# The order of TensorE's work over the last three tiles of a recommendation tower: one piece moved, four matmuls moved, two dropped

**Trace summary.** One profiled execution on the slowest core, in us unless ns is written; L12 is line 12 of the kernel. 1 busy time (PEld: TensorE's weight loads), 2 busy tenths in 40 slices (PEclk: granted clock), 3 DMA queues, 4 the chain that ended last, 5 costly groups with the idle time before them and its releaser, 6 DMA issues.

```text
span 356.3 us, 10710 instructions
## 1 busy us (share of the span) xinstructions
PE 343.9 (97%) x4408; PEld 335.3 (94%) x4408; DVE 240.2 (67%) x754; ACT 153.5 (43%) x223; POOL 249.0 (70%) x267
## 2 busy tenths in 40 slices
PE   6899989999999999999999999999999999999887
PEld 5699878999999999999999999999999999999887
DVE  3799998756857578557858668575785668773332
ACT  1256755445253543436362543535444363334300
POOL 6777777777777777777777777777777777777000
PEclk9899999999999999999999999999999999999999
DMA  6987966545545464457645465455754556442330
GB/s 189 289 276 241 252 156 125 133 102 131 104 106 115 132 124 113 84 113 134 127 104 114 115 125 108 98 116 120 136 112 91 109 131 112 105 97 57 70 69 1
DMA packets 76605, 44.88 MB, mean 126 GB/s; under 512 B 53246, under 2 KB 70510, under 8 KB 76557
## 3 DMA queue, kind: packets, MB, share of 16 engines
q1 hardware_dynamic: 66590, 26.86, 34.6%
q0 software_dynamic: 8320, 17.06, 20.0%
q10 hardware_dynamic: 1646, 0.29, 0.5%
HBM read 38.41 MB, written 5.76 MB: 124 GB/s over the span
## 4 chain that ended last, share of the span: by engine, by line
PE 85%; DVE 8%; DMA 3%; SPq 1%; issue 1%; ACT 1%
PE chosen_ps L605 19%; PE chosen_ps L607 18%; PE product L635 14%; PE layer_ps L649 11%; PE turned L618 8%; PE layer_ps L682 7%; DVE onehot L418 5%; PE layer_ps L643 4%; DMA gram<-in_tbl 3%; DVE table_lo L424 2%; PE layer_ps L687 1%; PE product L649 1%; PE chosen_ps L649 1%; SPq L287 1%; PE product L682 1%
## 5 line engine op out<-in xcount | busy, mean ns | idle before, releaser
L397 POOL DMA_INDIRECT rows<-in_tbl,ids x260 | 248.3, 955 | 80.4 <-issue 74.2
L418 DVE TENSOR_SCALAR onehot<-ids_spread,row_of 128x256 fp32r<-128x256 int32 x624 | 194.0, 380 | 5.8 <-DMA ids_spread<-in_ids_rows 5.1
L605 PE MATMUL chosen_ps<-onehot,table_hi 128*128 128x256 f32 x584 | 153.5, 298 | 0.3 <-DVE onehot L418 0.3
L607 PE MATMUL chosen_ps<-onehot,table_lo 128*128 128x256 f32 x584 | 144.1, 282 | 0.0
L605 PEld LDWEIGHTS chosen_ps<-onehot,table_hi 128*128 128x128 f32 x584 | 110.7, 190 | 1.5 <-DVE onehot L418 0.9
L607 PEld LDWEIGHTS chosen_ps<-onehot,table_lo 128*128 128x128 f32 x584 | 111.2, 190 | 0.0
L514 ACT COPY eT<-chosen_ps 128x256 f32<-128x256 f32 x78 | 49.9, 640 | 84.6 <-PE chosen_ps L607 78.1
L502 ACT COPY eT<-turned 128x512 f32<-128x512 f32 (+1 forms) x66 | 44.6, 676 | 58.5 <-PE turned L618 57.1
L635 PEld LDWEIGHTS product<-eT 128*54 128x54 f32 x2048 | 53.1, 130 | 4.8 <-issue 1.7
L635 PE MATMUL product<-eT 128*54 128x52 f32 x2048 | 55.4, 214 | 2.1 <-issue 1.0
L533 ACT COPY gram<-product 118x416 f32<-118x416 f32 x58 | 48.0, 929 | 21.7 <-PE product L635 20.3
(11 more groups left out here) (48 smaller groups left out, 127.8 us busy)
## 6 DMA issues: line engine op xcount, KB each, us to landing
ids_spread<-in_ids_rows SPq DMA_DIRECT2D x78, 128.0 KB
gram_dram<-gram SPq DMA_DIRECT2D x62, 87.8 KB
rows<-in_tbl,ids POOLq DMA_INDIRECT x260, 3.6
eT<-in_tbl SPq DMA_DIRECT2D x6, 512.0 KB, 8.6
pairs<-gram_dram SPq DMA_DIRECT2D x31, 58.5 KB
gram<-in_tbl SPq DMA_DIRECT2D x3, 512.0 KB, 9.5
xT<-in_xT SPq DMA_DIRECT2D x8, 128.0 KB, 5.3
w1p<-in_W_top SPq DMA_DIRECT2D x1, 702.0 KB
```

What stands on the lines that cost most here:

```text
L397: nc.gpsimd.indirect_dma_start(out=rows[:, at % ROWS_RING, :], out_offset=None, in_=tables[TABLE_OF[f]], in_offset=bass.IndirectOffsetOnAx ...
L418: made = nc.vector.tensor_scalar(onehot[:, at % PARTS_RING, j, :], ids_spread[:, i % IDS_RING, :], row_of[:, c:c + 1], None, ALU.is_equal)
L605: nc.tensor.matmul(chosen_ps[i % 2][:, 0:UNIT], table_hi[:, k, c, :], hot, start=(c == 0), stop=False)
L607: last = nc.tensor.matmul(chosen_ps[i % 2][:, 0:UNIT], table_lo[:, k, c, :], hot, start=False, stop=(c == CELLS - 1))
```

**Old kernel.**

| What | Value |
|---|---|
| Median of three runs | 357.69 us (357.35 to 358.04) |
| The profiled execution, own time | 358.12 us |
| Its span in the profile | 356.3 us |
| TensorE matmul, busy | 343.9 us (97%) |
| VectorE, ScalarE, GpSimd, busy | 240.2, 153.5, 249.0 us |
| TensorE's share of the chain that ended last | 85% |
| Granted TensorE clock, mean | 0.995 |

**Task.**

```python
# 2048 samples, 26 tables of 128-wide rows, dense features of width 128
e = stack([tbl_f[ids[:, f]] for f in range(26)], axis=1)
sd = einsum('bfd,bd->bf', e, dense)
ss = einsum('bfd,bgd->bfg', e, e)
z = concatenate([dense, sd, upper_triangle(ss)], axis=1)
h = maximum(concatenate([z, dense], axis=1) @ W_top1 + b_top1, 0)   # 607 -> 512
h = maximum(h @ W_top2 + b_top2, 0)                                 # 512 -> 256
y = h @ W_top3                                                      # 256 -> 1
```

**Modification.** The fourth piece (number 3) of tile 13's first layer moves from slot 3 of tile 15's turning stage to slot 6, behind the turning of the last lot. The four dense matmuls of tile 15 stood in front of its `pairs` matmuls; two of them now stand in front of tile 13's output piece and two in front of tile 14's. The two matmuls of `keep_warm`, whose results nobody reads, go.

```diff
-for _p, _m in enumerate([2, 3, 3, 3]):
+for _p, _m in enumerate([2, 3, 3, 6]):
     PIECE_AT.setdefault((TILES - 1, _m), []).append((TILES - 3, _p))
...
-            def keep_warm(T, n):
-
-                for who in range(2):
-                    pe.wait_ge(products_out[who], copied(who, T, BATCHES - 1))
-                for _ in range(n):
-                    nc.tensor.matmul(product[0][:, 0:N2], ident[:, :], w2[:, 0, :], start=True, stop=True)
+            def last_dense(job):
+
+                if job == TILES - 3:
+                    for who in range(2):
+                        pe.wait_ge(products_out[who], copied(who, TILES - 1, BATCHES - 1))
+                for p in {TILES - 3: (1, 2), TILES - 2: (0, 3)}[job]:
+                    dense_part(TILES - 1, p)
...
                     for job, p in PIECE_AT.get((s, m), []):
+                        if s == TILES and p == PIECES - 1:
+                            last_dense(job)
                         layer(job, p)
-            for who in range(2):
-                pe.wait_ge(products_out[who], copied(who, TILES - 1, BATCHES - 1))
-            for p in range(L1):
-                dense_part(TILES - 1, p)
-
-            pe.wait_ge(layer_out, PIECES * (TILES - 1) - 1)
-            keep_warm(TILES - 1, PAIRS_TURNS)
```

More of the change, by code:

```diff
@@ L84 @@
 PIECES = L1 + L2 + 1
-PAIRS_TURNS = 2
 SHARED_FROM = 13
```

**Outcome.** The kernel now needs 0.72% less time.

| What | Before | After |
|---|---|---|
| Median of six runs | 357.75 us (357.35 to 358.41) | 355.31 us (355.00 to 356.31) |
| Ratio after to before | | 0.9928, 95% interval 0.9914 to 0.9942 |
| The profiled execution, own time | 358.12 us | 356.31 us |
| Its span | 356.3 us | 354.5 us |

The ratio is 2.6 us (2.1 to 3.1 us) less time.

What follows compares the result with a forecast made beforehand. TensorE was taken to bound the end, until the last pairs from DRAM become the limit. 0.85 + 1.87 - 0.1 = 2.6 us, less a 0.2 us wait, left 2.4 us: 355.3 us predicted, range 354.8 to 356.2 us.

Steps and rivals of the forecast that it cites:

- the tail: Behind tile 14's output: 1.87 us of dense and unused matmuls in a row go, less 0.1 us.
- The 0.1 us given back: In the two waits for VectorE's h2T: 0.05 us added per wait, as two dense matmuls take 0.45 us against 0.36 us.
- The piece: Ahead of tile 15's products: moved matmuls (0.89 us) fill TensorE's 0.96 us wait for ScalarE; products start some 0.85 us earlier.
- its condition: At tile 15's last two lots: their rows have landed by the time they are turned, 0.89 us earlier.
- The wait for the last pairs: Where TensorE comes to the last pairs, about 346.2 us: a new wait of 0.2 us, at most 0.8.
- The way to a slower kernel: TensorE idles for the pairs, clock halves, some 5 us of matmuls take twice as long, end near 360.3 us; slower 0.03.
- the forecast of 2.4 us: Whole change: 0.85 + 1.87 - 0.1 = 2.6 us, less a new wait of 0.2 us, leaves 2.4 us.

**Why the prediction was right.**

**The main cause is the tail, and its term was right.** The forecast took 1.87 us of matmuls out of the row behind tile 14's output (1.00 us of dense matmuls that move into waits, 0.87 us that nobody reads) and gave 0.1 us back. With the piece put back to its old place, so that the tail alone was changed, the kernel took 356.83 us against 358.62 us before, ratio 0.9953 (0.9935 to 0.9971), 1.7 us less of the 2.6 us measured for the whole change. In traces, from the start of tile 15's products to the end, the kernel before took 20.45 and 20.46 us and the changed kernel 18.70 us when the last pairs were not late: 1.76 us less, against the forecast's 1.77 us. The halves were seen apart: dropping the unused matmuls alone gave 19.60 us, moving the dense ones with the unused kept gave 19.50 us. The 0.1 us given back is right in size and not in its reason. The forecast put it into the two waits, but with two dense matmuls in it the gap between the second layer and the output is 0.45 us instead of 0.43 us. Nearly all of the 0.1 us is instead that the first group of matmuls behind tile 14's output takes 0.1 us longer, whichever it is: the dense one before (0.55 us), the unused ones (0.97 us instead of 0.87 us) or the pairs' (0.55 us instead of 0.45 us) after.

**The piece: right where the rows are early, and its condition mostly did not hold.** The forecast took 0.85 us for filling ScalarE's wait with tile 13's fourth piece, "provided the rows of these lots have landed by then", and found no wait that spoke against it. In the one trace where they had, the products started 5.10 us behind tile 14's stores instead of 5.98 us, a gain of 0.88 us. In the other four traces with the moved piece TensorE waited 0.3 to 1.2 us in sum for gathered rows. In the old order two traces of four waited for them too, 0.5 and 0.8 us. The averages are 5.75 us with the piece moved (five traces) and 6.20 us without (four), 0.45 us apart, but the two sets overlap. With the last row late, the new place even costs: from the turning of the last lot to the products it took 1.22 us with the piece between (333.18 to 334.40 us), and 0.81 us in the kernel before (333.45 to 334.26 us), where only ScalarE's copy stood there.

The first trace of the kernel before held a sign of this, in the start of GpSimd's last gather and of TensorE's turning of its rows:

```profile
329.26 0.94 POOL L397 DMA_INDIRECT rows<-in_tbl,ids  x1 [0.30 <-issue]
332.78 0.27 PE L618 MATMUL turned<-ident,rows 128*128 128x128 f32 x1
```

The new order would have turned them 0.89 us earlier, at 331.89 us. With 2.84 us from the start of a gather to its landing, the shortest that a chain of these traces shows, they land at 332.10 us, 0.2 us too late. This is an estimate; no run held the gathers fixed.

The times do not settle the piece's size. Alone it gave a ratio of 0.9990 (0.9969 to 1.0012), 0.4 us, and the unchanged kernel, timed in the same way, also gave 0.9990. The 2.6 us of the whole change less the 1.7 us of the tail alone leave 0.9 us. Both agree with the forecast's 0.85 us and with the 0.45 us of the traces.

**The wait for the last pairs: not there in every execution.** The forecast counted 0.2 us, at most 0.8 us. The changed kernel's first trace waited 0.69 us, the kernel with the tail alone changed 0.64 us, and a second trace of the changed kernel not at all; between the two traces of the changed kernel the way from the products to the end differs by 0.89 us. A kernel whose last tile reads pairs that landed long ago, so that it never waits, took 355.49 us against the change's 355.55 us on the same chip, ratios to before 0.9924 (0.9909 to 0.9940) and 0.9929 (0.9911 to 0.9946). A wait of 0.85 us in nearly every execution does not fit that, nor the trace without any wait. A mean of 0.2 us fits, and so does none.

**The way to a slower kernel did not come.** The forecast's rival was that TensorE, idle for the pairs, falls to half its clock and the kernel ends near 360.3 us. In the trace in which it stood still for the pairs, the clock granted in that stretch and in the 4 us behind it is 1.00 (columns: us; busy time of TensorE, weight loads, VectorE, ScalarE and GpSimd; clock; DMA share; GB/s):

```profile
346.00:348.00 2.00, 1.31 (x11) 1.12 (x11) 0.10 (x1) 0.00 (x0) 0.00 (x0) 1.00 0.05 7
348.00:352.00 4.00, 3.69 (x33) 3.60 (x31) 1.83 (x6) 0.00 (x0) 0.00 (x0) 1.00 0.00 0
```

**What the terms add to.** By the traces 1.76 us and 0.45 us are 2.2 us, less a wait of 0 to 0.9 us; measured were 2.6 us (2.1 to 3.1 us). So the forecast of 2.4 us was met with its main term, the tail, right. If the piece's term was 0.4 us too large, as the traces' averages suggest, something not found made up for it, and the nearness of the sum is partly luck; if the piece gave 0.9 us, as the times leave for it, nothing is missing. The scatter allows both: the unchanged kernel, timed once more, came out 0.35 us below the runs of before beside it.

**What to carry to other kernels.**

Here the matmuls that stood in a row ahead of data that had already landed cost their full time (0.87 us of unused ones, 0.85 us gained without them). Look for the waits for another engine's short step (here 0.36 us of VectorE and its hand-over) and put independent matmuls of the same length there. Behind a step that waits for a DMA, filling ScalarE's copy time is a bet: here it won up to 0.88 us while the data was early and lengthened the path by 0.41 us when the data was late. A trace without a wait does not say how much earlier the data could have been used; look at when its transfer started. And where a difference of traces does not fit the difference of times, take a second trace before believing either: one execution in which a late landing cost 0.9 us looked exactly like a limit.

**What the hardware showed that was not expected.**

The last pairs landed late in one trace of the changed kernel and not in another, without more data or later issue. In the late case (first fence, loads issued from 343.06 us) DMA moved 100 to 200 GB/s until 346.0 us and then 8 to 20 GB/s until 347.2 us; in the other trace of the same kernel (second fence, issued from 343.27 us) it ended at 346.6 us. Both are DMA views of 342 to 350 us in slices of 0.2 us, busy share in tenths and GB/s:

```profile
DMA  3000000000100147433300000000000000000000
GB/s 37 2 0 0 0 0 0 0 0 18 49 0 0 44 123 202 148 105 102 118 10 8 10 10 10 20 3 0 0 0 0 0 0 0 0 0 0 0 0 0
```

```profile
DMA  9300030000010023213553000000000000000000
GB/s 97 36 3 0 0 82 0 0 0 0 15 46 5 0 61 108 64 46 100 151 172 115 15 0 0 0 0 0 0 0 0 0 0 0 0 0 0 0 0 0
```

A thin remainder at about a tenth of the rate held TensorE for 0.69 us. The Trainium skill, "DMA: Bandwidth & Descriptors", section "Why a DMA increments its semaphore by 16 and not by 1", says that a transfer is spread over up to 16 engines that finish independently and that only the full count means all data has landed. The thin remainder agrees with one engine or a few being behind; the views here do not split the rate by engine, so which one, and why, stays open.

The gathered rows scatter too. From the start of a lot's last gather on GpSimd to its landing the chains show 2.84, 2.91, 3.01, 3.28, 3.50 and 4.23 us, and the last gather itself started anywhere from 328.19 to 330.50 us. That start does not follow TensorE: GpSimd's 260 gathers run back to back, with a gap of 0.30 us between two in every kernel, and only their own summed time differs. Here are the earliest and the latest of the nine (the kernel with the tail alone changed, and the kernel before in its second trace; busy us, mean ns, then the gaps):

```profile
L395 POOL DMA_INDIRECT rows<-in_tbl,ids x260 | 247.4, 952 | 80.1 <-issue 77.1
L397 POOL DMA_INDIRECT rows<-in_tbl,ids x260 | 249.6, 960 | 80.2 <-issue 73.5
```

So GpSimd's gathers are a second chain, nearly as long as TensorE's way to the last products, and the change does not touch it. In the three traces where the last gather started latest (330.26 to 330.50 us) the products began at 334.12 to 334.40 us, in either order of the piece. In the other six they began 5.98 and 5.99 us behind tile 14's stores in the old order and 5.10 to 5.75 us in the new one. Why the gathers differ by 2.2 us in sum stays open.
